# Output-projection weights loaded under the last QKV tiles, ten projection tiles beside attention, token sums made on chip

## The diff under test

- The first layout of SBUF is changed so that Wo rows 0, 1, 6 and 7 and the first attention-output (o) tile find room beside the last QKV iteration. They are loaded before and between its transfers and split there; rows 2 to 5 are loaded after the last QKV tile and split by ScalarE and VectorE inside the first tail step. The first tile takes the rows in the order 0, 1, 6, 7, 2, 3, 4, 5. The bias bo is loaded in the chunk before.
- The tail has 10 steps, each with one attention batch (22 to 31) beside one projection tile (0 to 9). 6 projection tiles are left for the stage without attention, before 8.
- The tail's projection has two PSUM buffers, before one.
- The sums s1 to s4 of the first 1024 tokens are made on VectorE in four buffers of 128 x 2048 floats and split from there. They are no longer stored and loaded again; a21 and a22 are loaded straight into two of the buffers. The second 1024 tokens go through DRAM as before.
- The copy_o of the last batch, the store of the last o chunk (its first quarter has a semaphore of its own), and the loads of o, x and x1 around it stand in another order.

The diff, cut to its core:

```diff
...
 ATT_BATCHES = CHUNKS * BATCHES
 TAIL = QKV_ITERS - LAG
+EARLY = ATT_BATCHES - TAIL
+BASE = EARLY * P
+WO_ORDER = (0, 1, 6, 7, 2, 3, 4, 5)
...
+LATE = (OUT_TILES - EARLY) // 2
...
-MADE_X = ("s2", "s3", "s4", "s1")
+MADE_X = ("s3", "s1", "s2", "s4")
+SUM_ORDER = ("s2", "s3", "s4", "s1")
+MADE_ORDER = ("s1", "s3", "s2", "s4")
...
     with ExitStack() as beside_attention:
+        sb(beside_attention, "first_o_hi1", [P, KT, P], F32R)
+        sb(beside_attention, "first_o_lo1", [P, KT, P], F32R)
         sb(beside_attention, "bo", [P, HID])
-        for u in range(2):
-            sb(beside_attention, f"first_o_hi{u}", [P, KT, P], F32R)
-            sb(beside_attention, f"first_o_lo{u}", [P, KT, P], F32R)
+        split_pair(beside_attention, "first_o0", [P, KT, P])
     with ExitStack() as second_half:
-        sb(second_half, "over_silu", [P, FCH])
         for u in range(2):
...
+    with ExitStack() as beside_wo:
+        for name in MADE_X:
+            sb(beside_wo, f"{name}_made", [P, HK, HT])
...
         ps(stage1, "scores_ps", [P, QUADS, HEADS])
         ps(stage1, "pv_ps", [P, QUADS, HD])
+        ps(stage1, "proj_ps0", [P, HID])
     with ExitStack() as beside_attention:
-        ps(beside_attention, "proj_ps", [P, HID])
+        ps(beside_attention, "proj_ps1", [P, HID])
         ps(beside_attention, "turn_ps", [P, KT, P])
     for n in range(4):
...
+                if chunk == CHUNKS - 2:
+                    sp.dma_start(bo[:], b_o.partition_broadcast(P)).then_inc(bo_in, 16)
...
-            for n in range(2):
-                iteration(chunk, first + ITERS - 2 + n, None if last else n)
+                for n in range(2):
+                    iteration(chunk, first + ITERS - 2 + n, n)
+        def load_o(t, u, dst):
+            cols = at(sp, t * P)
+            sp.dma_start(dst, o_dram[:, bass.ds(cols, P)].rearrange("(k p) t -> p k t", p=P)).then_inc(o_in[u], 16)
+        def load_wo(k):
+            sp.dma_start(wo_raw[k][:], w_o[k]).then_inc(wo_in[k], 16)
+        sp.wait_ge(x_ready, KT * CHUNKS)
+        for k in (0, 1):
+            load_wo(k)
+        sp.wait_ge(o_stored, 64)
+        load_o(0, 0, first_o_raw)
+        load_o(1, 1, o_raw[1])
+        iteration(CHUNKS - 1, QKV_ITERS - 2, None)
+        for s, k in ((0, 6), (1, 7)):
+            sp.wait_ge(w_ready[s], QKV_ITERS)
+            load_wo(k)
+        sp.wait_ge(w_ready[2], QKV_ITERS)
+        load_o(2, 0, o_raw[0])
+        iteration(CHUNKS - 1, QKV_ITERS - 1, None)
         for s in range(SLOTS):
             sp.wait_ge(tile_done[s], QKV_ITERS)
-            sp.wait_ge(w_ready[s], QKV_ITERS)
-        def load_o(t, u):
-            cols = at(sp, t * P)
-            if not isinstance(t, int) or t > 1:
-                sp.wait_ge(o_ready, t - 1)
-            sp.dma_start(o_raw[u], o_dram[:, bass.ds(cols, P)].rearrange("(k p) t -> p k t", p=P)
-                         ).then_inc(o_in[u], 16)
-        load_o(0, 0)
-        for k in range(KT):
-            sp.dma_start(wo_raw[k][:], w_o[k]).then_inc(wo_in[k], 16)
+        for k in range(2, 6):
+            load_wo(k)
         load_half(CHUNKS - 1, 0)
-        load_o(1, 1)
-        sp.dma_start(bo[:], b_o.partition_broadcast(P)).then_inc(bo_in, 16)
         for u in range(2):
             sp.dma_start(x_tok[u][:], x[u * P:(u + 1) * P, :]).then_inc(x_tok_in[u], 16)
         load_half(CHUNKS - 1, 1)
             tile_no = at(sp, t + 0)
             normed_at = at(sp, (t + 1) * NORM_STEPS)
             stored_at = at(sp, (t // 2) * 16 + 16) if isinstance(t, int) else at(sp, (t + 2 - u) * 8)
-            if more:
-                load_o(t + 2, u)
+            if more and not (isinstance(t, int) and t == 0):
+                sp.wait_ge(o_ready, t + 1)
+                load_o(t + 2, u, o_raw[u])
...
         finish_tile(0, 0, True)
+        finish_tile(1, 1, True)
         store_o(CHUNKS - 2)
-        finish_tile(1, 1, True)
-        loop(sp, 1, FT // 2 - 2, pair)
+        loop(sp, 1, EARLY // 2 - 2, pair)
         sp.wait_ge(q_packed, ATT_BATCHES)
         sp.wait_ge(o_stored, 64 * (CHUNKS - 1))
         for u in range(2):
             start["load_o"](sp, u)
-        for u in range(2):
-            finish_tile(FT - 2 + u, u, False)
-            sp.wait_ge(x1t_stored[u], 16 * FT // 2)
-            start["load_x"](sp, u)
-            start["load_next_o"](sp, 0, u)
-        store_o(CHUNKS - 1)
+        finish_tile(EARLY - 2, 0, False)
+        sp.wait_ge(x1t_stored[0], 16 * EARLY // 2)
+        start["load_x"](sp, 0)
+        store_o(CHUNKS - 1, hand["last_o_stored"])
+        finish_tile(EARLY - 1, 1, False)
+        sp.wait_ge(x1t_stored[1], 16 * EARLY // 2)
+        start["load_x"](sp, 1)
...
+        pack(CHUNKS - 2, BATCHES - 1, 1, between=lambda: add_bias(0, 0))
...
+        def split_wo(k):
+            act.wait_ge(wo_in[k], 32 if k in (0, 1, 6, 7) else 16)
+            nc.scalar.copy(wo_hi[k][:], wo_raw[k][:]).then_inc(wo_hi_ready, 1)
+        def split_o(t, u):
+            act.wait_ge(o_in[u], (t - u) * 8 + 16)
+            if not isinstance(t, int) or t > 1:
+                act.wait_ge(proj_done, t - 1)
+            elif t == 1:
+                for s in range(SLOTS):
+                    act.wait_ge(tile_stored[s], 16 * QKV_ITERS)
+            src = first_o_raw if isinstance(t, int) and t == 0 else o_raw[u]
+            nc.scalar.copy(o_hi[u][:], src).then_inc(o_hi_ready, 1)
...
+                if last and s == 0:
+                    split_o(0, 0)
+                    for k in (0, 1):
+                        split_wo(k)
+                elif last and s == 1:
+                    for k in (6, 7):
+                        split_wo(k)
...
-        def step(t, u, last):
-            b = t + (TAIL + 1)
-            batch(b)
-            if not last:
                 split_o(t + 1, 1 - u)
             if not isinstance(t, int) or t > 0:
                 take_x1t(t - 1, 1 - u)
             act.wait_ge(norm_step, t * NORM_STEPS + 5)
             nc.scalar.activation(root[:], moments[:, 1:2], ACT.Sqrt, bias=eps[:]).then_inc(root_ready, 1)
         tail(act, step)
-        b = ATT_BATCHES - 1
-        batch(b, next_k=False)
+        copy_o(ATT_BATCHES - 1)
...
+            if beside_v:
+                beside_v()
...
         def split_o(t, u):
             dve.wait_ge(o_hi_ready, t + 1)
-            nc.vector.tensor_tensor(o_lo[u][:], o_raw[u], o_hi[u][:].bitcast(F32),
+            src = first_o_raw if isinstance(t, int) and t == 0 else o_raw[u]
+            nc.vector.tensor_tensor(o_lo[u][:], src, o_hi[u][:].bitcast(F32),
                                     ALU.subtract).then_inc(o_ready, 1)
+        def split_wo(at):
+            k = WO_ORDER[at]
+            dve.wait_ge(wo_hi_ready, at + 1)
+            nc.vector.tensor_tensor(wo_lo[k][:], wo_raw[k][:], wo_hi[k][:].bitcast(F32),
+                                    ALU.subtract).then_inc(wo_ready, 1)
+        def split_last_wo():
+            for n in range(4, KT):
+                split_wo(n)
         def norm(t, u):
                 dve.wait_ge(x1_stored[u], (t - u) * 8)
                 dve.wait_ge(x1_turned, t - 1)
-            nc.vector.tensor_tensor(y_tok[u][:], proj_ps[:], x_tok[u][:], ALU.add).then_inc(norm_step, 1)
+            nc.vector.tensor_tensor(y_tok[u][:], proj_ps[u][:], x_tok[u][:], ALU.add).then_inc(norm_step, 1)
             dve.wait_ge(norm_step, at_step + 1)
             for n in range(2):
                 nc.vector.bn_stats(stats[:, n, :], y_tok[u][:, n * 512:(n + 1) * 512]).then_inc(norm_step, 1)
                                     ALU.subtract, ALU.mult).then_inc(norm_step, 1)
         split_o(0, 0)
-        for k in range(KT):
-            dve.wait_ge(wo_hi_ready, k + 1)
-            nc.vector.tensor_tensor(wo_lo[k][:], wo_raw[k][:], wo_hi[k][:].bitcast(F32),
-                                    ALU.subtract).then_inc(wo_ready, 1)
+        for n in range(4):
+            split_wo(n)
         def step(t, u, last):
-            softmax(t + (TAIL + 1))
-            turn_o(t + TAIL)
+            softmax(t + TAIL, split_last_wo if isinstance(t, int) and t == 0 else None)
+            turn_o(t + TAIL - 1)
             if last:
                 start["split_lo"](dve, 0)
             else:
                 split_o(t + 1, 1 - u)
             norm(t, u)
         tail(dve, step)
-        softmax(ATT_BATCHES - 1)
-        for b in (ATT_BATCHES - 2, ATT_BATCHES - 1):
-            turn_o(b)
+        turn_o(ATT_BATCHES - 1)
...
-        scores(TAIL, TAIL * SOFTMAX_STEPS)
-        probs_by_v(TAIL)
-        for s in range(SLOTS):
-            pe.wait_ge(tile_staged[s], QKV_ITERS)
-        def project(t, u, ks, first):
-            for k in ks:
+        def project(t, u, order, first=False, closes=False):
+            for n, k in enumerate(order):
                 if first:
-                    pe.wait_ge(wo_ready, k + 1)
+                    pe.wait_ge(wo_ready, n + 1)
```

(221 more changed lines are left out.)

75 lines of the change are left out of this document (35 added, 40 removed).

## The computation

```python
q, k, v = (x @ W.T + b).reshape(B, S, 32, 32)          # W, b of q, k and v
scores = jnp.einsum('bshd,bsgd->bshg', q, k) * inv_sqrt_d
scores = jnp.where(scores > 0.001, scores, -jnp.inf)
out = jnp.einsum('bshg,bsgd->bshd', softmax(scores), v).reshape(B, S, 1024)
x = layernorm(x + out @ Wo.T + bo)
xf = x / 128
inter = silu(xf @ w_gate.T) * (xf @ w_up.T)            # 2752 wide
inter_q = trunc(clip(inter * 128, -128, 127)).astype(int8)
down = trunc(clip((inter_q @ w_down.T) * 128, -128, 127)).astype(int8)
return layernorm(x + down)
```

## Baseline

| what | before |
|---|---|
| measured time, median of 3 | 2061.48 us (2059.67 to 2063.76) |
| the profiled execution's own time | 2061.05 us |
| its span in the trace | 2059.3 us |
| TensorE busy | 1970.4 us (96% of the span) |
| VectorE busy | 1355.2 us (66%) |
| ScalarE busy | 972.4 us (47%) |
| GpSimd busy | 161.7 us (8%) |
| share of TensorE in the chain that ended last | 82% |
| share of VectorE, and of DMA, in it | 5%, 5% |
| mean granted TensorE clock | 0.979 of full speed |
| moved by DMA | 273.14 MB, mean 133 GB/s |

### Its profile

One profiled execution on the slowest core, in us unless ns is written; L12 is line 12 of the kernel. 1 busy time (PEld: TensorE's weight loads), 2 busy tenths in 40 slices (PEclk: granted clock), 3 DMA queues, 4 the chain that ended last, 5 costly groups with the idle time before them and its releaser, 6 DMA issues.

```text
span 2059.3 us, 29042 instructions
## 1 busy us (share of the span) xinstructions
PE 1970.4 (96%) x10376; PEld 1603.9 (78%) x10376; DVE 1355.2 (66%) x1891; ACT 972.4 (47%) x1276; POOL 161.7 (8%) x92
## 2 busy tenths in 40 slices
PE   8999999999968999889999999999899999999997
PEld 6878888888856777668888888888678888888885
DVE  3234676676567865587777778566887777776546
ACT  4335666666646741354444444322654454455222
POOL 0001211211113211000000002000000000002000
PEclk9999999999987999999999999999999999999999
DMA  6459569669377358911111111743521111114222
GB/s 201 147 182 243 167 164 243 191 174 248 106 210 207 129 173 261 337 52 61 61 41 61 61 42 47 247 153 116 214 71 41 61 61 41 61 41 148 74 74 92
DMA packets 217938, 273.14 MB, mean 133 GB/s; under 512 B 107920, under 2 KB 169488, under 8 KB 213392
## 3 DMA queue, kind: packets, MB, share of 16 engines
q1 hardware_dynamic: 217872, 272.25, 43.0%
HBM read 205.11 MB, written 67.11 MB: 132 GB/s over the span
## 4 chain that ended last, share of the span: by engine, by line
PE 82%; DVE 5%; DMA 5%; SPq 4%; issue 2%; ACT 1%; POOL 0%; ACTq 0%; DVEq 0%
PE bank L2002 39%; PE tile_ps L798 22%; PE bank L2043 15%; PE bank L1103 2%; DMA x<-o_scratch 1%; SPq L396 1%; PE pv_ps L821 1%; PE scores_ps L810 1%; SPq L387 1%; SPq L1121 1%; PE proj_ps L859 1%; DMA x_sum_scratch<-x_sums 1%; SPq L370 1%; DMA v_in<-qkv_scratch 1%; SPq L435 1%
## 5 line engine op out<-in xcount | busy, mean ns | idle before, releaser
L798 PE MATMUL tile_ps<-x_hi,w_hi 128*128 128x512 f32 x768 | 302.6, 394 | 9.4 <-DVE x_lo L668 9.2
L798 PE MATMUL tile_ps<-x_lo,w_hi 128*128 128x512 f32 x768 | 299.8, 390 | 0.0
L798 PE MATMUL tile_ps<-x_hi,w_lo 128*128 128x512 f32 x768 | 299.5, 390 | 0.0
L673 DVE TENSOR_TENSOR w_lo<-w_raw,w_hi 128x1024 fp32r<-128x1024 f32 x96 | 124.5, 1296 | 230.8 <-ACT w_hi L536 229.6
L2043 PE MATMUL bank<-inner,down_hi 128*128 128x512 f32 x704 | 226.8, 394 | 1.4 <-DVE down_lo L1616 1.4
L2043 PE MATMUL bank<-inner,down_lo 128*128 128x512 f32 x672 | 215.3, 391 | 0.0
L2002 PE MATMUL bank<-s_hi,t_hi 128*128 128x512 f32 x504 | 199.2, 395 | 6.9 <-issue 3.6
L2002 PE MATMUL bank<-s_hi,t_lo 128*128 128x512 f32 x504 | 197.7, 392 | 0.0
L2002 PE MATMUL bank<-s_lo,t_hi 128*128 128x512 f32 x504 | 196.2, 389 | 0.0
L798 PEld LDWEIGHTS tile_ps<-x_hi,w_hi 128*128 128x128 f32 x768 | 144.6, 188 | 44.8 <-DVE w_lo L673 8.0
L798 PEld LDWEIGHTS tile_ps<-x_hi,w_lo 128*128 128x128 f32 x768 | 144.6, 188 | 30.4
(11 more groups left out here) (168 smaller groups left out, 3749.3 us busy)
## 6 DMA issues: line engine op xcount, KB each, us to landing
w_raw<-in_w_qkv SPq DMA_DIRECT2D x96, 512.0 KB, 4.0
pair_raw<-in_w_gu SPq DMA_DIRECT2D x84, 512.0 KB, 4.2
qkv_scratch<-stage SPq DMA_DIRECT2D x96, 256.0 KB, 3.2
down_raw<-in_w_d SPq DMA_DIRECT2D x32, 704.0 KB, 4.1
q_in<-qkv_scratch SPq DMA_DIRECT2D x32, 256.0 KB, 7.0
k_in<-qkv_scratch SPq DMA_DIRECT2D x32, 256.0 KB, 9.8
v_in<-qkv_scratch SPq DMA_DIRECT2D x32, 256.0 KB, 12.5
o_scratch<-o_out SPq DMA_DIRECT2D x16, 512.0 KB, 7.6
```

Of the source, the lines that this page charges most:

```text
L673: nc.vector.tensor_tensor(w_lo[s][:], w_raw[s][:], w_hi[s][:].bitcast(F32), ALU.subtract).then_inc(w_ready[s], 1)
L798: last = nc.tensor.matmul(tile_ps[s][:], w[s][:, k, :], x[:, k, :], start=(k == 0 and n == 0), stop=(k == KT - 1 and n == 2))
```

## Timing with the edit

Faster: a run takes 0.99% less time than it did.

The kernel after the change takes 2042.20 us (median of 4 runs, 2040.64 to 2043.73), the kernel before 2062.56 us beside it (4 runs, 2059.67 to 2063.76). The ratio is 0.9901 with a 95% interval of 0.9888 to 0.9915: 20.4 us or 1.0% faster. The profiled execution took 2042.90 us, its span is 2041.1 us.

The account below looks back on a forecast made before the run. TensorE bounds the whole span but idles 42.2 us between QKV and feed-forward. First feed-forward product at 582 + 156 + 85.5 = 823.5, not 856.17, 32.7 us earlier: 2061.5 - 32.7 = 2028.8, called 2030 us, range 2015 to 2046.

Parts of the forecast that it names:

- 12 of opening: After the last QKV tile: 12 us added for queued Wo, q, k, v and x loads and four more VectorE splits.
- ten steps of 14.4: Tail: each step of one batch and one tile stays 14.4 us, set by VectorE's softmax, norm and splits; 144 us.
- a quarter of 118 us: Late stage without attention: six tiles in place of eight, 118 x 6/8 = 88.5 us.
- that queue: Opening: four Wo rows, the last chunk's q, k, v and the first x tile still queue after 582; within the 12 us.
- the jam: Tail loads: o tiles would be loaded ahead of the jam in which one took 21.28 us.
- 3 us fewer waits for the norm: Late stage: on-chip sums remove stores and loads, late turns had waited 10.0 us; 3 us off, to 85.5.
- the mechanism that I had named for a slower kernel: Late o store, tile 12 load and sum blocks in series, and s1 to s4 splits, 20 us each: 2069 us; slower 0.05.

## Afterwards

### Why the prediction was right, and where its size was off

**The direction, and the cause.** I forecast 2030 us with a range of 2015 to 2046; measured were 2042.2 us, 20.4 less than before, where the forecast had 31.5. The main cause of the gain is that half of Wo and the first o tiles are loaded under the last QKV tiles, so that the first projection tile can start beside batch 22. With these loads alone put back behind the last QKV tile the kernel took 2054.6 us, so they carry 12.4 of the 20.4 us. In the traces the stretch from the last QKV tile to the first product of tile 10, with the same work in each, took 186.3 us before, 170.3 after, and 183.5 with the loads put back. TensorE then waited 10.8 us for the first Wo split at the opening, where after the change its first projection product follows the scores of batch 22 without a wait. The early loads and the moved steps work together: before the change TensorE stood still for 9.0 us there, because batch 22's softmax ran with no product beside it, and with tile 0 placed beside it but its operands late it stood still as long. Early loads without the moved steps were not tried, nor the Wo rows apart from the o tiles.

**Ten steps beside attention.** I left the stretch from the last QKV tile to the stage without attention at 156 us, as 12 of opening and ten steps of 14.4, and took a quarter of 118 us off behind it. The step itself was right: 14.4 us before and after (713.34 - 698.92). With one PSUM buffer in place of two the kernel took 2043.8 us, 1.6 more and within the scatter, so the second buffer isn't where the gain lies. Put like for like, the forecast took the first ten tiles from 186.3 to 156 us, 30.3 less, and the last six from 87.4 to 85.5; they lost 16.0 and 1.8.

**The step that was mis-sized: 12 us of opening.** I forecast 156 us from the last QKV tile to the stage without attention, 12 of opening and 144 of steps; the trace shows 170.3. The 14.3 us more are two terms. Batch 22's first softmax instruction starts at 586.96, 2.0 us after the last QKV tile, and batch 23's at 619.01, 32.1 us later, so the opening costs 34.0 us (585.01 to 619.01) less one step of 14.4, which is 19.6 us, not 12: x tile 0 was issued behind the q, k and v loads of the last chunk, took 17.2 us to land, and TensorE waited 12.0 us before the turn of tile 0. I had named that queue in the prediction and priced it too low. The other term I had not at all: the step in which tile 4's o stood behind the store of an o chunk took 21.1 us (669.37 - 648.24), 6.7 more than the 14.4 I had put for it. I had taken it that the o tiles were now ahead of the jam; only the first three are.

**The late stage, right for a wrong reason.** I forecast 85.5 us for the last six tiles; they took 85.6. But I got there by taking 3 us fewer waits for the norm off 118 x 6/8 = 88.5 us. The 10.0 us of waits for the norm went, and one of 8.8 us came in their place: tile 12's o was issued late, and its split stands in front of tile 10's moments on VectorE and of its root on ScalarE. That the number came out is luck. Late loads behind the last o chunk's store were the mechanism that I had named for a slower kernel, at 20 us and 20 more for the splits of the sums; the first cost 8.8 us, and in the 100 us behind the first feed-forward product no wait is over 2.4 us. The sums made on chip took the DMA share of the last six tiles from 0.89 to 0.73 and DMA traffic from 273.14 to 262.61 MB; the six tiles got 1.8 us shorter. How much of that is the sums was not measured alone.

**Where the expected gain went.** Into those three transfers. With the x tiles moved ahead of q, k and v alone the kernel took 2038.5 us, with tile 4's and tile 12's o moved ahead alone 2036.0 us, with all three 2028.3 us, near the 2030 us of the forecast, though by other terms: 162.7 us for ten tiles and 79.6 for six, where I had 156 and 85.5. Moved alone, part of each gain came back at the next late transfer: x tile 0 in time brought its norm 12.3 us forward and shortened ten tiles by only 5.6, as batch 24 then waited for q, k and v behind the x tiles (2.9 us at its scores), and the wait for tile 12's o grew from 8.8 to 10.7 us. Together they gave 14.0 us, more than 3.7 + 6.2. That difference is not clear of the scatter, as the runs of each kernel moved alone spread over 5 and 7 us; in the single traces the stretch from the last QKV tile to the first feed-forward product became 5.0, 6.1 and together 13.6 us shorter.

The Trainium skill's page DMA: Bandwidth & Descriptors, section Queues, rings and completion order, says that each DMA engine takes the descriptors of a ring in the order in which they were put there. The traces agree: the first 512 KB x tile took 17.2 us to land behind twelve loads of 256 KB and 7.4 us when issued ahead of them, and the median of the sixteen x tiles of the whole stretch was 4.2 us.

**What stays open.** About 8 us of the gain belong to the moved steps, the sums made on chip and the moved bias load together. None of the three was tried alone, and the bias load is a rival that I had overlooked. Before the change it stood in the opening, between the q, k and v loads and the x tiles, and SyncE spent 12.2 us on issuing it (595.18 to 607.43), so that x tile 0 was issued at 607.47; after the change it takes SyncE 3.9 us at 346.73, under the QKV tiles, and x tile 0 goes out at 594.57. The QKV part may have paid for it: it ended 2.7 us later, and TensorE waited 2.2 us for VectorE at 360, where it had waited 0.5. In the profiled runs of the five experiments, which all keep the bias load there, the QKV part ended between 583.2 and 584.8, against 582.3 before. The kernel with the loads put back was 8.9 us faster than the one before by the medians and only 1.7 us in the traces (2059.3 and 2057.6), because its profiled execution lay 4.9 us above its median; behind the first feed-forward product that execution took 1203.3 us, where the other kernels with the change took 1198.5 to 1200.2, which may be a part of it.

### What to carry to other kernels

Compare two traces at points where the same work is done, not at the ends of stages: here the stage with attention grew from 156 to 170 us while the kernel got faster, since ten tiles are done in it in place of eight. When loads are moved ahead of a boundary, list what is still issued behind it and in which order it is first needed; a small tile that gates a norm belongs in front of a large load that is needed a step later. Look, too, at which engine's program has an early stage of the next tile in front of a late stage of this one: there a late transfer stops work that doesn't need it. When several transfers of one queue are late, move them together, since each one moved alone can give back part of its gain at the next, and a miss by one of them doesn't refute the cause.

### What the runs showed of the hardware

About half of the gain of the first ten tiles was not idle time. There TensorE's idle time fell by 7.5 us and its busy time by 8.5 us for the same matmuls, and the granted clock of the stretch rose from 0.88 to 0.94 of 2.4 GHz. What the lower of its two levels costs can be read beside the wait of 8.8 us: a pair of projection matmuls took 0.62 us in front of it, at 780.60, and 1.05 us behind it, at 792.64, where the granted clock was 0.55 (790.05 to 796.00). With all three transfers moved ahead it was 0.97 with 17.0 us idle (162.67 - 145.69), but the busy time stayed at 145.7 us: the further 7.6 us there are idle time alone. So the mean granted clock of a stretch does not tell the busy time: it counts idle time too, as from 610 to 615 us in the trace after the change, where TensorE does nothing and the granted clock is 0.61.

Issuing is not free either, and its price varies: the same 512 KB load of the bias, one vector written to all 128 partitions, held SyncE for 12.2 us behind the q, k and v loads and for 3.9 us in the middle of the QKV stage. With the early loads put back, two o tiles issued in that same place held it for 14.1 us, so the price goes with the place in the queue and not with the bias alone. The two issues of the bias load in the chain that ended last, before and after:

```profile
595.18 12.25 SPq L435
...
346.73 3.91 SPq L426
```
